# Retention scores and state product over 64 rows a head, in the two row halves of the array

### Which function is being tuned?

```python
def body(S, inp):                      # one chunk; S: state of each head, 64 x 128
    qb, kb, vb = inp
    attn = einsum('bhid,bhjd->bhij', qb, kb) * Dmask
    o_intra = einsum('bhij,bhje->bhie', attn, vb)
    o_cross = einsum('bhid,bhde->bhie', qb * cross_decay, S)
    S = chunk_decay * S + einsum('bhid,bhie->bhde', kb * k_decay, vb)
    return S, o_intra + o_cross
```

### Which lines change?

`qbd` becomes `qT`, filled by one copy; the zeroing of `qbd` is gone. Scores are eight matmuls of 64 rows by 128 columns in place of four of 128 rows by 256 columns, even heads in rows 0 to 63 and odd heads in rows 64 to 127, into different banks. The state product takes 64 rows of `qT` and of the state; all intra products come first, then all state products. Heads are therefore stored even ones first in the scores and the gate. TensorE's loop body holds four steps, one a batch, so the state's index is a constant.

```diff
--- before.py
+++ after.py
@@ -103,7 +103,7 @@
             xt = sb(c1, "xt", [P, D])
             qk = sb(c1, "qk", [P, 2 * H, DK])
             state = sb(c1, "state", [P, B, PAIRS * DV])
-            qbd = sb(c1, "qbd", [P, PAIRS, 2, P])
+            qT = sb(c1, "qT", [P, PAIRS, P])
             v = sb(c1, "v", [P, H, DV])
             sg = sb(c1, "sg", [P, H, DV])
             sc = sb(c1, "sc", [P, H, P])
@@ -346,6 +345,10 @@
             pe.matmul(dst, lh, rl, start=False, stop=False)
             return pe.matmul(dst, ll, rh, start=False, stop=stop)
 
+
+        def slot(head):
+
+            return head % 2 * PAIRS + head // 2
 
         def row_tile(t):
             return (t % B) * CH + t // B
@@ -516,7 +519,6 @@
         def _(pool):
             for at, value in enumerate((-0.5, LN_EPS, RMS_EPS)):
                 pool.memset(pool_c[:, at], value).then_inc(pool_c_set, 1)
-            pool.memset(qbd[:], 0.0).then_inc(qbd_zero, 1)
             pool.wait_ge(pool_c_set, 3)
             minus_half, ln_eps, rms_eps = (pool_c[:, at] for at in range(3))
 
@@ -593,6 +595,10 @@
                     act.wait_ge(onT_ps, 2 * t + j + 1)
                     act.copy(onTh[:, 4 * j:4 * j + 4].rearrange("p h t -> p (h t)"), ps[:, 4 + j]).then_inc(onT_hi, 1)
 
+            def gates(half):
+
+                return sg[:].rearrange("p (a r) e -> p r a e", a=2)[:, 2 * half:2 * half + 2]
+
             def step(t, first, last):
                 if not first:
                     for j in range(2):
@@ -605,22 +611,18 @@
                 if first:
                     split_pieces(act, 11, 12, True)
                 act.wait_ge(qkT_ps, 2 * t + 1)
-                qT = ps[:, 0].rearrange("p (r i) -> p r i", r=PAIRS)
-                if first:
-                    act.wait_ge(qbd_zero, 1)
-                act.copy(qbd[0:64, :, 0], qT[0:64]).then_inc(qT_ok, 1)
-                act.copy(qbd[64:128, :, 1], qT[64:128]).then_inc(qT_ok, 1)
+                act.copy(qT[:].rearrange("p r i -> p (r i)"), ps[:, 0]).then_inc(qT_ok, 1)
                 act.wait_ge(qkT_ps, 2 * t + 2)
                 act.copy(kT.rearrange("p r j -> p (r j)"), ps[:, 1]).then_inc(kT_ok, 1)
                 act.wait_ge(g_ps, 2 * t + 1)
-                act.activation(sg[:, 0:4].rearrange("p h e -> p (h e)"), ps[:, 4], ACT.Silu).then_inc(sg_ok, 1)
+                act.activation(gates(0), ps[:, 4].rearrange("p (r a e) -> p r a e", a=2, e=DV), ACT.Silu).then_inc(sg_ok, 1)
                 if not last:
                     make_h(t + 1)
                 if first:
                     act.wait_ge(tab_in, 48)
                     split_pieces(act, 12, 14, True)
                 act.wait_ge(g_ps, 2 * t + 2)
-                act.activation(sg[:, 4:8].rearrange("p h e -> p (h e)"), ps[:, 5], ACT.Silu).then_inc(sg_ok, 1)
+                act.activation(gates(1), ps[:, 5].rearrange("p (r a e) -> p r a e", a=2, e=DV), ACT.Silu).then_inc(sg_ok, 1)
                 if not last:
                     hT_round(t + 1)
                 if first:
@@ -1045,7 +1047,7 @@
 
             def onT_turn():
                 for j in range(H):
-                    ins = pe.transpose(ps[:, 4 + j // 4, (j % 4) * P:(j % 4) * P + P], sc[:, j], ident)
+                    ins = pe.transpose(ps[:, 4 + j // 4, (j % 4) * P:(j % 4) * P + P], sc[:, slot(j)], ident)
                     if j % 4 == 3:
                         ins.then_inc(onT_ps, 1)
 
@@ -1056,7 +1058,7 @@
                 if j == H - 1:
                     ins.then_inc(attn_ps, 1)
 
-            def step(t, first=False, last=False, cross=True, update=True):
+            def step(t, b, first=False, last=False, cross=True, update=True):
 
                 pe.wait_ge(hT_lo, t + 1)
                 project(0, Q0, 512, 0, first)
@@ -1087,10 +1089,11 @@
                 project(4, G0, 1024, 0, first).then_inc(g_ps, 1)
 
                 pe.wait_ge(kT_ok, t + 1)
-                pe.wait_ge(qT_ok, 2 * t + 2)
-                for r in range(PAIRS):
-                    ins = pe.matmul(ps[:, r // 2, (r % 2) * 256:(r % 2) * 256 + 256], kT[:, r],
-                                    qbd[:, r].rearrange("p a i -> p (a i)"), start=True, stop=True)
+                pe.wait_ge(qT_ok, t + 1)
+                for j in range(H):
+                    rows = slice(64 * (j % 2), 64 * (j % 2) + 64)
+                    ins = pe.matmul(ps[:, j % 2, (j // 2) * P:(j // 2) * P + P], kT[rows, j // 2], qT[rows, j // 2],
+                                    start=True, stop=True)
                 ins.then_inc(s_ps, 1)
                 project(5, G0, 1024, 512, first).then_inc(g_ps, 1)
                 if not last:
@@ -1100,16 +1103,14 @@
                 pe.wait_ge(v_ok, t + 1)
                 if cross:
                     pe.wait_ge(state_ok, t + 1 if update else STEPS - B + 1)
-                b = t % B
+                o = [ps[:, 2 + j % 2, (j // 2) * DV:(j // 2) * DV + DV] for j in range(H)]
                 for j in range(H):
-                    o = ps[:, 2 + j // 4, (j % 4) * DV:(j % 4) * DV + DV]
-                    if isinstance(t, int):
-                        s_in = state[:, b, (j // 2) * DV:(j // 2) * DV + DV]
-                    else:
-                        s_in = state[:, bass.ds(b, 1), (j // 2) * DV:(j // 2) * DV + DV].rearrange("p a n -> p (a n)")
-                    ins = pe.matmul(o, sc[:, j], v[:, j], start=True, stop=not cross)
-                    if cross:
-                        ins = pe.matmul(o, qbd[:, j // 2, j % 2], s_in, start=False, stop=True)
+                    ins = pe.matmul(o[j], sc[:, slot(j)], v[:, j], start=j < 2, stop=not cross, skip_group_check=True)
+                if cross:
+                    for j in range(H):
+                        rows = slice(64 * (j % 2), 64 * (j % 2) + 64)
+                        ins = pe.matmul(o[j], qT[rows, j // 2], state[rows, b, (j // 2) * DV:(j // 2) * DV + DV],
+                                        start=False, stop=True, skip_group_check=True)
                 ins.then_inc(o_ps, 1)
                 if not update:
                     return
@@ -1122,14 +1123,13 @@
 
             pe.wait_ge(consts_in, 32)
             hT_turn(0)
-            step(0, first=True, cross=False)
-            with pe.Fori(1, B) as t:
-                step(t, cross=False)
-            with pe.Fori(B, STEPS - B) as t:
-                step(t)
-            with pe.Fori(STEPS - B, STEPS - 1) as t:
-                step(t, update=False)
-            step(STEPS - 1, last=True, update=False)
+            for b in range(B):
+                step(b, b, first=b == 0, cross=False)
+            with pe.Fori(1, CH - 1) as c:
+                for b in range(B):
+                    step(c * B + b, b)
+            for b in range(B):
+                step(STEPS - B + b, b, last=b == B - 1, update=False)
             pe.wait_ge(on_ok, STEPS)
             onT_turn()
             pe.wait_ge(onT_lo, 2 * STEPS - 1)
```

More of the change, by code:

```diff
@@ L176, in build_program @@
         qT_ok = sem("qT_ok")
-        qbd_zero = sem("qbd_zero")
         v_ps = sem("v_ps")
```

### What does the profiler show before the change?

The page is one execution under the profiler, slowest core; times in us unless marked ns, Lnnn a source line. Parts: engine busy times, 40 slices in busy tenths (PEclk is TensorE's granted clock), DMA queues, the critical chain, the costliest instruction groups (busy, mean ns, idle before and its releaser), DMA issues.

```text
span 2807.6 us, 33628 instructions
## 1 busy us (share of the span) xinstructions
PE 2782.6 (99%) x13408; PEld 2313.1 (82%) x13408; DVE 1297.2 (46%) x1847; ACT 735.4 (26%) x1216; POOL 176.8 (6%) x304
## 2 busy tenths in 40 slices
PE   8999999999999989999999999999999999999999
PEld 6888888888888878888888888888888888888887
DVE  6544454444445443223222335555555575455444
ACT  4222222222222243222222223222222242222221
POOL 1111111111111110000000000000000000000000
PEclk9999999999999999999999999999999999999999
DMA  4000000000000141011101122221222332112101
GB/s 152 15 15 22 15 15 19 18 15 15 22 15 15 45 124 54 11 45 45 45 7 38 45 90 77 89 75 75 75 75 75 120 120 86 64 60 82 67 30 45
DMA packets 71147, 148.61 MB, mean 53 GB/s; under 512 B 4928, under 2 KB 16320, under 8 KB 67008
## 3 DMA queue, kind: packets, MB, share of 16 engines
q1 hardware_dynamic: 71104, 148.01, 15.1%
HBM read 97.66 MB, written 50.33 MB: 53 GB/s over the span
## 4 chain that ended last, share of the span: by engine, by line
PE 97%; DVE 1%; ACT 1%; DMA 0%; issue 0%; POOL 0%; DVEq 0%; ACTq 0%; POOLq 0%
PE ps L345 29%; PE ps L347 29%; PE ps L346 29%; PE ps L1110 2%; PE ps L1092 2%; PE ps L1112 2%; PE ps L1048 1%; PE ps L1119 1%; PE ps L1083 1%; PE ps L1144 1%; PE ps L1033 0%; DVE Wl L339 0%; ACT Wh L337 0%; DMA stage<-L_attn_v_w 0%; DVE h2Tl L892 0%
## 5 line engine op out<-in xcount | busy, mean ns | idle before, releaser
L345 PE MATMUL ps<-h2Th,Wh 128*128 128x512 f32 x1728 | 672.5, 389 | 1.4 <-DVE h2Tl L892 1.1
L347 PE MATMUL ps<-h2Th,Wl 128*128 128x512 f32 x1728 | 672.2, 389 | 0.0
L346 PE MATMUL ps<-h2Tl,Wh 128*128 128x512 f32 x1728 | 672.2, 389 | 0.0
L345 PEld LDWEIGHTS ps<-h2Th,Wh 128*128 128x128 f32 x1728 | 324.4, 188 | 69.7 <-DVE h2Tl L892 2.0
L347 PEld LDWEIGHTS ps<-h2Th,Wl 128*128 128x128 f32 x1728 | 324.4, 188 | 67.3
L346 PEld LDWEIGHTS ps<-h2Tl,Wh 128*128 128x128 f32 x1728 | 324.4, 188 | 67.3
L345 PE MATMUL ps<-Wh,hTh 128*128 128x512 f32 x768 | 319.6, 416 | 3.3 <-DVE hTl L755 2.2
L346 PE MATMUL ps<-Wl,hTh 128*128 128x512 f32 x768 | 304.3, 396 | 0.0
L347 PE MATMUL ps<-Wh,hTl 128*128 128x512 f32 x768 | 304.2, 396 | 0.0
L898 DVE TENSOR_TENSOR u<-ps,sg 128x512 f32<-128x512 f32 x88 | 60.9, 692 | 405.1 <-ACT sg L666 405.0
L996 DVE TENSOR_TENSOR hh<-ps,sg 128x512 f32<-128x512 f32 x128 | 88.5, 691 | 307.9 <-ACT sg L716 307.9
(11 more groups left out here) (132 smaller groups left out, 3802.6 us busy)
## 6 DMA issues: line engine op xcount, KB each, us to landing
xt<-L_attn_hidden_states SPq DMA_DIRECT2D x32, 256.0 KB, 2.7
x_dram<-rc SPq DMA_DIRECT2D x32, 256.0 KB, 2.1
x2t<-x_dram SPq DMA_DIRECT2D x8, 1024.0 KB, 5.5
res<-L_attn_hidden_states SPq DMA_DIRECT2D x8, 1024.0 KB, 5.4
y_dram<-res SPq DMA_DIRECT2D x8, 1024.0 KB, 4.3
x2t<-y_dram SPq DMA_DIRECT2D x8, 1024.0 KB, 5.5
res<-y_dram SPq DMA_DIRECT2D x8, 1024.0 KB, 5.6
xTh_dram<-h2Th SPq DMA_DIRECT2D x8, 1024.0 KB, 3.9
```

The source lines that it names most:

```text
L345: pe.matmul(dst, lh, rh, start=start, stop=False)
L346: pe.matmul(dst, lh, rl, start=False, stop=False)
L347: return pe.matmul(dst, ll, rh, start=False, stop=stop)
```

### How fast was the old version?

| | |
|---|---|
| measured time, median | 2809.45 us |
| span of the profiled execution | 2807.6 us |
| TensorE matmul busy, whole span | 2782.6 us (99%) |
| VectorE, ScalarE, GpSimd busy | 46%, 26%, 6% |
| 525 to 556 us, one step: TensorE busy | 31.00 us of 31.00, granted clock 1.00 |
| the same stretch: VectorE, ScalarE busy | 14.62 us, 7.15 us |
| `qbd` copies on ScalarE (L611, L612) | 32 each, median 580 and 585 ns |

### What did the forecast say?

TensorE was taken to bound the retention stage. Net savings of 0.33 us in each of 32 steps (scores) and 0.67 us in each of 28 (state product), together 29 us, gave 2,780 us, range 2,760 to 2,824.

### Faster or slower?

The edit saved 1.2% of the run time.

The changed kernel takes 2776.77 us (2776.43 to 2776.9, four runs) against 2809.44 us before, 32.7 us less: a ratio of 0.9883, with a 95% interval from 0.9871 to 0.9895. The prediction was 2,780 us.

A forecast was written before the change was run, and what follows sets the result against it.

The forecast's parts named there:

- TensorE bounds the stage: Retention stage: TensorE busy 31.00 us of a 31.00 us window at granted clock 1.00, so only array time counts.
- The pace of row halves taken from the state update's column halves: Scores and cross matmuls: row halves overlap at the state update's 0.064 us an instruction, against 0.112 us on the whole array.
- The state product's saving: Cross matmuls with the state: 0.76 us less, minus one shape change, net 0.67 us in each of 28 steps.
- The scores' saving: Retention scores: from 1.54 to 1.03 us, two shape changes charged, net 0.33 us less in each of 32 steps.
- The charge for changing the array's shape: Retention stage: each change of array shape costs 0.09 us; two charged to the scores, one to the cross part.
- The saving stays on the path: After the cross part: normalisation ends at 536.73 us, before TensorE needs it at 537.49 us, so the saving is kept.
- The longer loop body: TensorE's unrolled loop: removes register work that is in the shadow; longer bodies could add small gaps, no size given.
- The copy that ScalarE no longer makes: ScalarE: one copy goes and nothing waits for it; no saving counted.
- The way to the other side: Retention stage: row halves don't overlap; scores cost 1.79 us, 0.25 us more; time about 2,826 us; chance of slower 0.24.

### Why was the prediction right, and which term was mis-sized?

The main cause is that two matmuls of 64 rows in different row halves of the array run at the same time when the halves alternate in the program. The eight scores, and likewise the eight state products, take 1.09 us as sixteen instructions that alternate between the halves. With every head in rows 0 to 63 (odd heads then use the even heads' data), and nothing changed in the matmuls' number, shape or order, they take 1.98 us and the kernel 2829.65 us in place of 2776.77 us. The Trainium skill, "TensorE: Matmul & The Clock Gate", Part 3 on packing small matmuls, says that small matmuls addressed to different tiles of the array run concurrently in it. This trace agrees: every 0.11 us two instructions start with two halves, and one with one half.

**TensorE bounds the stage, so array time counts in full: right.** TensorE was busy throughout a step of 30.97 us, and is busy throughout one of 29.85 us. The span fell by 32.5 us, and 32.6 us of that was already won when the MLP stage began.

**The pace of row halves taken from the state update's column halves (0.064 us an instruction): right in effect.** Sixteen instructions in row halves took 1.09 us, 0.068 us each with the entry and exit in it, against 1.03 us for the sixteen in column halves and 1.79 us for eight matmuls on the whole array.

**The state product's saving, 0.67 us a step: right.** The intra and state products together went from 3.66 to 2.97 us, 0.69 us less.

**The scores' saving, 0.33 us a step: the right mechanism, but mis-sized.** This term makes most of the difference between the predicted 29 us and the measured 32.7 us. I had put the cost before at 1.54 us, the distance from the first score matmul's start to the next projection matmul's start. That distance is short, because the projection matmul behind the 256-column scores started early, 0.03 us after the last score instruction, and its own successor came only 0.42 us later, where projection matmuls otherwise follow each other at 0.23 us. Measured from the matmul ahead to the second one behind, and less two ordinary steps of 0.233 us, the scores cost 1.72 us before (2.19 us in all) and 1.29 us after (1.76 us in all): 0.43 us less. The score instructions' own starts before, 0.216 us apart, agree: 8 x 0.216 = 1.73 us. The cost after was 0.08 us above the predicted 1.21 us (1.03 us and two shape changes of 0.09 us), which took back part of the miss. The kernel before with the scores alone over 64 rows took 2795.94 us, 13.8 us less than before, which is 0.43 us x 32; the predicted size would have given 10.6 us.

**The charge for changing the array's shape, 0.09 us each: right for the late start, but that is only half the price.** The scores started 0.33 us after the last projection matmul instead of 0.23 us, and their second pair 0.21 us after the first, where later pairs follow at 0.11 us. With every head in rows 0 to 63, where nothing overlaps, the kernel took 20.0 us more than on the whole array. About 2 us of that are the scores' pace (1.79 in place of 1.72 us, 32 times); the other 18 us over 92 changes, two in each of 32 steps and one more in each of 28, make an estimate of 0.19 us a change. The forecast bore it because the 1.03 us taken from the state update already held delays of that kind: its eight pairs, 0.109 us apart, would fill only 0.87 us. The Trainium skill, "TensorEngine Tiling (Array Packing)", Key Properties, says that a change of the tiling mode drains the engine. The trace agrees that a change costs time, about 0.1 us ahead of the first start and 0.1 us behind it; a drain as such it doesn't show.

**The saving stays on the path: right.** VectorE's normalisation still ends 0.75 us before TensorE needs it (0.76 us before), because both run from the end of the state product. The longer loop body moved nothing: the unrolled loop with grouped products on the whole array took 2809.69 us, and the kernel before 2809.65 us. The copy that ScalarE no longer makes was not put back alone; the savings of the scores and the state product, 0.43 us in 32 steps and 0.69 us in 28, make 33.1 us, against 32.7 us measured, and leave nothing for it.

**The way to the other side, stationary loads of 128 columns passing one at a time: it didn't happen.** I gave it 2,826 us. Its time without overlap was well placed, as the kernel with every head in rows 0 to 63 took 2829.65 us, but with alternating halves the loads start in pairs, too, one pair every 0.11 us.

### What carries over to other kernels?

Where a product contracts only 64 rows, holding the operands block-diagonally with zeros costs the whole array's pace, while two row halves share it. That was measured with float32 matmuls of 128 columns, the halves writing into different banks; whether they could share a bank was not tried. Write the matmuls so that the halves alternate; the same matmuls in blocks, four of one half and then four of the other, took 2809.16 us here, no less than the zero-filled form. To size such a part, measure from a matmul well ahead of it to one well behind it, since the start of the very next one can lie early.

### What was not expected?

With the halves in blocks of four heads, sixteen instructions took 1.64 us, 0.34 us less than the 1.98 us in one half. That is three starts of 0.11 us, where a single overlap at the boundary was expected. The trace's sixteen score starts of one step lie at 522.22, 522.43, 522.54, 522.65, 522.77 (two), 522.88, 522.99 (two), 523.10 (two), 523.21, 523.32, 523.43, 523.54 and 523.66 us. They fit two rows of eight, each with 0.21 us after its first start and 0.11 us after the others: one from 522.22 to 523.10 us, the other from 522.77 to 523.66 us. Read so, the second half's first instruction, ninth in the program, started together with the first half's fifth. Had the program's order been kept, two instructions of the first half would have started within 0.01 us of each other, and with one half alone none are closer than 0.11 us. The trace doesn't name the halves, so this is a reading and isn't shown; what sets that reach was not tried.
